# Spare matmuls, two PSUM banks and no pause on GpSimd around the routing and the second attention

## Chip, cores, metric

One core of a Trainium2 chip runs the whole program in one launch. The metric is device microseconds (us) of an execution, taken as the median of several runs. Below, PE is TensorE, DVE is VectorE, ACT is ScalarE, POOL is GpSimd and SP is SyncE, whose queue issues most of the transfers.

## What is computed

Two layers over an input of 16 batches of 250 tokens, 256 features each (4,000 tokens): a tokenizer that is a cosine transform, an attention with 16 heads, a routed layer with one of 8 experts for each token, a retention ("attention1") and a routed layer with 4 of 32 experts for each token beside a shared one.

```python
h = tok(x)                                   # cosine transform, projection, bias
h = h + attn0(layernorm(h))                  # 16 heads of 64, rotary, causal softmax
h = h + ffn0(layernorm(h))                   # idx = argmax(softmax(x @ Wg + bg)); gelu MLP of that expert
h = h + attn1(layernorm(h))                  # q k^T * decay ** distance, times v, times Wo
h = h + ffn1(layernorm(h))                   # top 4 of 32: rows sorted by expert, capacity 256, plus shared MLP
```

## The kernel before

The program runs in five blocks, one after the other, and each engine has a program of its own in each block, written out by hand. Engines meet at semaphores only.

**attention0** (0 to 640 us) walks the batches two at a time; PE, ACT, DVE and POOL are all busy for most of it. DVE also takes the statistics for the coming layernorm: `route_statistics` and `route_moments` (line 755 copies the moments of a batch); after the last batch it adds the epsilon, and ACT takes the root (`root`).

**Routing** (640 to 713 us, the first part of ffn0) takes the 16 batches one at a time. For batch b, DVE normalizes its 250 rows (`norm`, L1077), PE transposes them into PSUM in four transposes (`turn`, L969), ACT copies that to SBUF (`turn_out`, L1036), PE makes the logits of 8 experts in eight matmuls of 8 columns (`logits`, L978), DVE picks the largest (`choose`, L1084 to L1095), PE counts the ranks within each expert in five small matmuls (`ranks`, L986 to L990), DVE turns ranks into row numbers (`place`, L1103 to L1111), and POOL writes the rows to their places in `xs` in DRAM with two indirect transfers (L1178). POOL first runs a one-element addition, called a pause here (L1176). The transposed rows have one PSUM bank (`tps`) and one copy in SBUF (`xT`), so `turn` of a batch waits for the copy of the batch ahead of it, and the copy waits for the logits that read the copy ahead. PE's order is: turn(0), logits(0), turn(1), and then for each b: logits(b+1), ranks(b), turn(b+2). Behind the last batch PE multiplies out weights for attention1 (L1005 to L1026, "the fold"), ACT copies them (L1056), and 39 expert tiles follow (713 to 810 us), whose first rows SP loads once the last indirect transfer has landed.

**attention1** (810 to 1056 us) is a pipeline over steps k = -3 to B+1 (B = 16): in step k several batches are in work at once, each in another stage. At its end a batch has been gated (top 4 of 32), and POOL sends it out in eight indirect transfers of about 1.2 us (`scatter`, L1894), behind a pause of its own (L1906), which waits for DVE's L1784 (`rowi_set`). DVE then normalizes the next rows (`scale_second`, L1741), for which PE waits (`c_pT`, L1555). Before its first work here PE clears 44 semaphores that ffn1 uses (L1549 and the line behind it), and SP waits for that (`sems_cleared`) before it loads the rows of batch 5 and the weights of ffn1.

**ffn1** (1059 to 1200 us) takes expert tiles; POOL adds their results into DRAM (L2162), about 1.55 us for one transfer. A last join follows.

The rows of a PE clock column below are the granted TensorE clock: 1.00 is 2.4 GHz, 0.50 is 1.2 GHz.

## Time and profile before

| | us |
|---|---|
| median of 3 runs | 1225.35 (1223.96 to 1227.14) |
| the profiled execution | 1224.72 |
| its span | 1222.9 |
| attention0 / routing / expert tiles / attention1 / ffn1 and join | 640 / 73 / 97 / 246 / 167 |
| busy share of the span: PE / DVE / ACT / POOL | 84% / 64% / 53% / 72% |
| mean granted clock of PE | 0.924 |

The span runs from the first to the last instruction that the trace holds; 1.8 us lie around it. A row of a timeline gives the start, the duration, the engine, the line of the kernel, the operation, what it writes and reads, how many instructions were merged, and in brackets how long the engine sat idle before it and what ended that; "issue" means that the profile shows nothing that it waited for. PEld is PE's loading of weights, which runs beside its matmuls.

### The profile page before, as it was taken

To read this page: it belongs to the slowest core of one execution; us is meant where nothing else is said; L and a number is where in the kernel's file an instruction comes from. 1 tells how busy PE (TensorE), PEld (TensorE's weight loads), DVE (VectorE), ACT (ScalarE), POOL (GpSimd) and SP (SyncE) were. 2 spreads that over 40 slices of the span, in tenths; PEclk is the share of its full clock that TensorE was granted. 3 is DMA by queue.
4 is the path that set the end of the run, shared out by engine and by line. 5 is a ranking of instruction groups with operands and counts; after the bars stand their busy time and mean duration, and the time that the engine had idled before them with its cause. 6 is when DMAs were issued, how large, how long until landed. Compare 5 with 4: busy or idle time off the path is not lost. (4 is left out here: it accounts for less than half of the span.)

```text
span 1222.9 us, 25325 instructions
## 1 busy us (share of the span) xinstructions
PE 1025.6 (84%) x6932; PEld 818.8 (67%) x6933; DVE 784.4 (64%) x3434; ACT 653.1 (53%) x1915; POOL 886.4 (72%) x902
## 2 busy tenths in 40 slices
PE   5679999999999999998878799959999997398840
PEld 3457777777777777777657667737878875286730
DVE  4677778877777877787647644426777766144423
ACT  3267677777777777776751133325766765122200
POOL 0688899988889898889735647731677777488870
PEclk9789999999999999999995589979999998699975
DMA  5100110011111018992009746644886211288869
GB/s 186 34 18 18 54 53 19 34 52 52 52 52 52 9 43 349 417 415 94 1 7 280 183 87 108 110 114 116 257 237 171 49 35 26 58 137 146 146 107 383
DMA packets 102737, 145.57 MB, mean 119 GB/s; under 512 B 27627, under 2 KB 85346, under 8 KB 98444
## 3 DMA queue, kind: packets, MB, share of 16 engines
q1 hardware_dynamic: 67356, 119.23, 29.5%
q0 software_dynamic: 35312, 25.51, 13.0%
q8 instruction: 32, 0.52, 0.2%
q14 instruction: 37, 0.30, 0.1%
HBM read 59.21 MB, written 94.57 MB: 126 GB/s over the span
## 5 line engine op out<-in xcount | busy, mean ns | idle before, releaser
L570 ACT ACTIVATE pr<-sm,nmax 125x125 f32<-125x125 f32 (+1 forms) x512 | 224.6, 443 | 8.7 <-DVE nmax L718 8.5
L837 POOL TENSOR_TENSOR pr<-pr,rinv 125x250 f32<-125x250 f32 (+1 forms) x256 | 203.1, 815 | 16.7 <-DVE rinv L725 16.7
L825 POOL TENSOR_TENSOR rot<-rot,cst 128x500 f32<-128x500 f32 x128 | 149.3, 1167 | 60.2 <-DVE rot L736 58.5
L1894 POOL DMA_INDIRECT xe<-c_xr,c_rowi x128 | 152.7, 1193 | 42.8 <-issue 42.8
L577 ACT COPY prT<-PT 125x750 f32<-125x750 f32 x128 | 100.6, 786 | 132.1 <-PE PT L431 132.0
L718 DVE CUSTOM_DVE_ANT_0 sm<-Sp,cst 125x125 f32<-125x125 f32 (+1 forms) x512 | 150.0, 349 | 30.4 <-issue 28.5
L431 PEld LDWEIGHTS PT<-cst,pr 125*125 125x125 f32 x768 | 93.9, 189 | 52.9 <-issue 51.9
L431 PE MATMUL PT<-cst,pr 125*125 125x125 f32 x768 | 117.2, 289 | 10.1 <-POOL pr L837 10.0
L422 PE MATMUL Sp<-kT,qT 64*125 64x125 f32 (+1 forms) x1024 | 117.7, 349 | 0.4 <-POOL qT L830 0.4
L460 PE MATMUL Pj<-wo,oT 128*125 128x256 f32 x768 | 102.7, 283 | 1.4 <-DVE oT L703 1.4
L460 PEld LDWEIGHTS Pj<-wo,oT 128*125 128x125 f32 x768 | 99.1, 187 | 5.6 <-DVE oT L703 1.6
L444 PE MATMUL O<-prT,v 125*64 125x250 f32 x512 | 82.9, 401 | 17.8 <-DVE oT L703 15.8
L570 ACT ACTIVATION_READ_ACCUMULATOR pr<-sm,nmax 125x1 f32 x512 | 97.1, 190 | 0.0
L736 DVE STREAM_SHUFFLE rot<-gen 128x500 f32<-128x500 f32 x128 | 92.6, 723 | 0.0
L830 POOL TENSOR_TENSOR qT<-qT,rot 128x500 f32<-128x500 f32 x64 | 82.0, 1281 | 5.0
L410 PE MATMUL gen<-zA,wA 128*128 128x250 f32 x256 | 78.3, 328 | 6.8 <-DVE rot L736 5.7
L830 POOL TENSOR_TENSOR kT<-kT,rot 128x500 f32<-128x500 f32 x64 | 80.2, 1252 | 5.0
L422 PEld LDWEIGHTS Sp<-kT,qT 64*125 64x125 f32 x1024 | 66.7, 186 | 22.8 <-issue 21.8
L1397 POOL DMA_INDIRECT ys<-b_yo,b_ydest x39 | 60.8, 1558 | 19.9 <-POOL b_scrap L1396 17.3
L411 PE MATMUL gen<-zB,wB 128*128 128x250 f32 x256 | 67.0, 284 | 0.0
L2021 PE MATMUL d_pgu<-d_xT,ffn_wgu 128*128 128x256 f32 x256 | 62.1, 386 | 0.0
L725 DVE RECIPROCAL rinv<-sums 125x4 f32<-125x4 f32 x128 | 22.2, 173 | 55.0 <-ACT pr L570 54.1
(282 smaller groups left out, 2476.1 us busy)
## 6 DMA issues: line engine op xcount, KB each, us to landing
xs<-wraw SPq DMA_DIRECT2D x32, 1024.0 KB, 23.6
xe<-wraw SPq DMA_DIRECT2D x16, 530.0 KB, 5.2
ffn_x<-xe SPq DMA_DIRECT2D x32, 265.0 KB, 3.3
ffn_wgu<-in_L_ffn_w_gate_up_dram SPq DMA_DIRECT2D x32, 256.0 KB, 5.3
xin<-in_x_dram SPq DMA_DIRECT2D x16, 500.0 KB, 4.1
b_xg<-xs SPq DMA_DIRECT2D x39, 128.5 KB, 2.5
acc<-wraw SPq DMA_DIRECT2D x9, 512.0 KB, 6.0
b_w<-in_L_ffn_W_dram SPq DMA_DIRECT2D x16, 256.0 KB, 5.6
```

What stands on the lines that cost most here:

```text
L422: mm = pe.matmul(S[0:HT, hd, at:at + HT * (it + 1)], qT[r, s.par, t, at:at + HT], kT[r, s.par, t, 0:HT * (it + 1)], start=True, stop=True)
L431: mm = pe.transpose(PT[0:HT, hd, HT * j:HT * j + HT], pr[:, t % 2, hd, HT * j:HT * j + HT], ident[0:HT, 0:HT])
L444: pe.matmul(bank[HD * hd:HD * hd + HD, at:at + N], v[:, s.par, 0, hc], prT[:, hd, 0:N], start=True, stop=False)
L460: mm = pe.matmul(P[0:HT, D * it:D * it + D], oT[:, x_part, grp % 2, c, HT * it:HT * it + HT], wo[:, y_part, 2 * grp + c, :], start=(grp + ...
L570: e = act.activation(pr[:, t % 2, hd, c], sm[:, t % 2, hd, c], ACT.Exp, bias=nmax[:, t % 2, it, hd:hd + 1], scale=-1.0, accum_out=sums[:, ...
L577: act.copy(prT[:, :, :], PT[0:HT, :, 0:3 * HT]).then_inc(pt_out, 1)
L718: e = dve.tensor_tensor_reduce(sm[:, t % 2, hd, c], S[0:HT, hd, c], cst[0:HT, C_MASK + HT * (1 - it):C_MASK + N], -HD ** -0.5, 3e38, ALU.a ...
L736: dve.stream_shuffle(rot[:, k % 2, :], gen[bank][:, 0:2 * N], [(i + 16) % 32 for i in range(32)]).then_inc(emptied[bank], 1)
L825: pool.tensor_tensor(turned, turned, cst[:, C_SIN:C_SIN + N].unsqueeze(1).broadcast_to([128, 2, N]), ALU.mult).then_inc(rot_set, 1)
L830: pool.tensor_tensor(to, to, turned, ALU.add).then_inc(roped, 1)
L837: e = pool.tensor_tensor(part, part, rinv[:, t % 2, :, it:it + 1].broadcast_to([HT, 2, HT * (it + 1)]), ALU.mult)
L1894: pool.indirect_dma_start(xe[:, :], bass.IndirectOffsetOnAxis(ap=rowi[:, q, it, c:c + 1], axis=0), xr[:, q, it, :], None, bounds_check=E * ...
```

## The change

In attention0 `route_moments` of a batch moves from the end of one step of DVE to place 1 of the step after the next, and epsilon and root of the last batch move two places later.

In the routing, `xT` and the PSUM bank of the turns are doubled (`tps` and `pX[0]`, the tiles `b_tps` and `b_pxT`), DVE normalizes and PE turns three batches ahead where it was two, and ACT's loop is unrolled. PE gets extra matmuls whose results nobody reads (`fillers`: 128x256 in f32, into a spare bank): eight at its start and four behind each of the 13 turns in the loop. POOL's pause is gone.

In attention1, SP clears the 44 semaphores where PE did, at step 0. PE runs 11 fillers there, and 24 at its end, once `o_added` shows the last batch's product used and POOL has issued four of the last batch's eight transfers (`nearly_dispatched`). POOL's pause is gone here too.

```diff
@@ -612,7 +612,7 @@
                             tok_out(s, n, s.b + 2)
                     if isinstance(s.b, int) and s.b == 0 and t in (1, 2):
                         weights_high(t - 1)
-                    if isinstance(s.b, int) and s.b == B and t == 2:
+                    if isinstance(s.b, int) and s.b == B and t == 4:
                         root(act, g, 0, NT - 2, 1)
 
             st = Start()
@@ -777,9 +777,9 @@
                         invert_sums(s, t)
                         if t == 5 and within(before.b):
                             route_statistics(before)
-                        if t == 7 and within(before.b):
-                            route_moments(before)
-                    elif t == 0:
+                    if t == 1 and within(before.before().b):
+                        route_moments(before.before())
+                    if isinstance(s.b, int) and s.b == B and t == 2:
                         dve.wait_ge(g.mv_kept, B - 1)
                         dve.tensor_scalar(g.rstd[:, 0:NT - 2], g.mv[:, 0:NT - 2, 1], EPS, None, ALU.add).then_inc(g.eps_done, 1)
                     if isinstance(s.b, int) and s.b == 0 and t in (2, 3):
@@ -888,7 +888,7 @@
         xn = sb("b_xn", [HT, SLOTS, 2, XW])
         stats = sb("b_stats", [HT, 2, 6])
         mv, rstd = g.mv, g.rstd
-        xT = sb("b_xT", [128, DC, N])
+        xT = sb("b_xT", [128, 2, DC, N])
         lg = sb("b_lg", [HT, 2, E0])
         top = sb("b_top", [HT, 2, 8])
         topi = sb("b_topi", [HT, 2, 8], U32)
@@ -929,6 +929,7 @@
         tps, lps, rps = ps("b_tps"), ps("b_lps"), ps("b_rps")
         pX, pA, pB = [ps("b_pxT"), tps], [rps, ps("b_pA")], [ps("b_pB"), lps]
         pF, pR = ps("b_pF"), ps("b_pR")
+        turned_x = [tps, pX[0]]
         block = ctx.enter_context(nc.Block())
 
         g.ATTENTION1_IN = 16 * 9
@@ -963,10 +964,10 @@
         def _(pe):
             def turn(b, slot):
                 pe.wait_ge(ln_done, b + 1)
-                wait_for(pe, t_out, b)
+                wait_for(pe, t_out, b - 1)
                 for c in range(DC):
                     for it in range(2):
-                        mm = pe.transpose(tps[:, N * c + HT * it:N * c + HT * it + HT],
+                        mm = pe.transpose(turned_x[b % 2][:, N * c + HT * it:N * c + HT * it + HT],
                                           xn[:, slot, it, 128 * c:128 * c + 128], ident[0:HT, 0:HT])
                 mm.then_inc(t_full, 1)
 
@@ -975,7 +976,7 @@
                 wait_for(pe, lg_out, b)
                 for it in range(2):
                     for c in range(DC):
-                        mm = pe.matmul(lps[0:HT, E0 * it:E0 * it + E0], xT[:, c, HT * it:HT * it + HT],
+                        mm = pe.matmul(lps[0:HT, E0 * it:E0 * it + E0], xT[:, b % 2, c, HT * it:HT * it + HT],
                                        wgate[:, c, :], start=(c == 0), stop=(c == DC - 1))
                 mm.then_inc(lg_full, 1)
 
@@ -989,16 +990,23 @@
                 pe.matmul(rps[:, 2 * E0:3 * E0], g.onesb[:, :], hot[:, 0, :], start=True, stop=False)
                 pe.matmul(rps[:, 2 * E0:3 * E0], g.onesb[:, :], hot[:, 1, :], start=False, stop=True).then_inc(rank_full, 1)
 
+            def fillers(n):
+                for _ in range(n):
+                    pe.matmul(pR[:, 0:256], ident, cst[:, 0:256], start=True, stop=True)
+
             pe.wait_ge(gate_in, 48)
+            fillers(8)
             turn(0, 0)
+            turn(1, 1)
             logits(0)
-            turn(1, 1)
+            turn(2, 2)
             for b in range(B):
                 if b + 1 < B:
                     logits(b + 1)
                 ranks(b)
-                if b + 2 < B:
-                    turn(b + 2, (b + 2) % SLOTS)
+                if b + 3 < B:
+                    turn(b + 3, (b + 3) % SLOTS)
+                    fillers(4)
             pe.wait_ge(g.attention1_in, g.ATTENTION1_IN)
             for c in range(DC):
                 for r in range(DC):
@@ -1031,14 +1039,13 @@
         def _(act):
             def turn_out(b):
                 act.wait_ge(t_full, b + 1)
-                if not (isinstance(b, int) and b == 0):
-                    act.wait_ge(lg_full, b)
-                act.copy(xT[:, :, :], tps[:, 0:2 * N].rearrange("p (c n) -> p c n", c=DC)).then_inc(t_out, 1)
+                wait_for(act, lg_full, b - 1)
+                act.copy(xT[:, b % 2, :, :], turned_x[b % 2][:, 0:2 * N].rearrange("p (c n) -> p c n", c=DC)).then_inc(t_out, 1)
 
             turn_out(0)
             turn_out(1)
             root(act, g, NT - 2, NT, 2)
-            with act.Fori(2, B) as b:
+            for b in range(2, B):
                 turn_out(b)
             def chunks(bank):
                 return bank[:, :].rearrange("p (c e) -> p c e", c=DC)
@@ -1126,21 +1133,23 @@
                 return e
 
             row_number(0)
-            then(row_number(1))
+            row_number(1)
+            then(row_number(2))
             norm(0)
             norm(1)
+            norm(2)
             statistics(B - 1)
             dve.memset(shift[:, E0:E0 + 1], -4.0 * E0 * XROWS)
             dve.memset(caps[:, 0:TILES0], float(E0 - 1))
             dve.memset(caps[:, TILES0:2 * TILES0], float(E0 * XROWS - 128))
             dve.tensor_copy(fill_row[:, :], tcst[:, C_BASE0:C_BASE0 + E0])
-            for slot in range(2, SLOTS - 1):
+            for slot in range(3, SLOTS - 1):
                 row_number(slot)
             then(row_number(SLOTS - 1))
             for b in range(B):
                 choose(b)
-                if b + 2 < B:
-                    norm(b + 2)
+                if b + 3 < B:
+                    norm(b + 3)
                 place(b, b % SLOTS)
 
             dve.wait_ge(counted, B)
@@ -1173,7 +1182,6 @@
         def _(pool):
             def scatter(b, slot):
                 pool.wait_ge(row_set, b + 1)
-                pool.tensor_tensor(scrap[0:1, 8 + b:9 + b], scrap[0:1, 2:3], scrap[0:1, 3:4], ALU.add)
                 for it in range(2):
                     pool.indirect_dma_start(xs[:, :], bass.IndirectOffsetOnAxis(ap=rowi[:, slot, it:it + 1], axis=0),
                                             xn[:, slot, it, :], None, bounds_check=E0 * XROWS - 1,
@@ -1475,10 +1483,10 @@
 
         pT, pG, pv, psc, po, psm, pgu = ps("pT"), ps("pG"), ps("pv", 2), ps("psc"), ps("po"), ps("psm"), ps("pgu")
 
-        zeroed, sems_cleared = sem("c_zeroed"), sem("c_sems_cleared")
+        zeroed, nearly_dispatched = sem("c_zeroed"), sem("c_nearly_dispatched")
         y_in = g.y_in
         stat3, mv3, eps3, norm3, shifted = sems("stat3 mv3 eps3 norm3 shifted")
-        powered, log_set, paused = sem("c_powered"), sem("c_log_set"), sem("c_paused")
+        powered, log_set = sem("c_powered"), sem("c_log_set")
         t3_full, t3_out, g_full, g_out, v_full, v_out = sems("t3_full t3_out g_full g_out v_full v_out")
         dec_exp, dec1, dec2, dec_set, ln_set, wgt_set, wgm_set = sems("dec_exp dec1 dec2 dec_set ln_set wgt_set wgm_set")
         s_full, s_out, o_full, o_added = sems("s_full s_out o_full o_added")
@@ -1516,7 +1524,8 @@
             def step(s):
                 k = s.k
                 if k == 0:
-                    sp.wait_ge(sems_cleared, 1)
+                    for held in g.ffn1_sems.values():
+                        sp.sem_clear(held)
                 if k + 5 < B:
                     fetch_rows(sp, g, ys, k + 5)
                 if s.gone:
@@ -1545,9 +1554,11 @@
                 pe.matmul(psm[0:HT, 2 * E:3 * E], g.onesb[:, 0:HT], hots[:, 0, :], start=True, stop=False)
                 pe.matmul(psm[0:HT, 2 * E:3 * E], g.onesb[:, 0:HT], hots[:, 1, :], start=False, stop=True).then_inc(rank_full, 1)
 
-            for s in g.ffn1_sems.values():
-                pe.sem_clear(s)
-            pe.sem_inc(sems_cleared, 1)
+            def fillers(n):
+                for _ in range(n):
+                    pe.matmul(po[:, 0:256], ident, cst[:, 0:256], start=True, stop=True)
+
+            fillers(11)
 
             def turn(dst_full, src):
                 for c in range(DC):
@@ -1639,6 +1650,9 @@
                     mm.then_inc(sdn_full, 1)
 
             run_steps(pe, step)
+            pe.wait_ge(o_added, B)
+            pe.wait_ge(nearly_dispatched, 1)
+            fillers(24)
 
         @block.scalar
         def _(act):
@@ -1902,9 +1916,9 @@
                 k = s.k
                 if s.gone:
                     pool.wait_ge(rowi_set, 4 * k - 4)
-                    wait_for(pool, paused, k - 2)
-                    pool.tensor_tensor(scrap[0:1, 6:7], scrap[0:1, 2:3], scrap[0:1, 3:4], ALU.add).then_inc(paused, 1)
                     scatter(s.slot(2), 0)
+                    if k == B + 1:
+                        pool.sem_inc(nearly_dispatched, 1)
                     scatter(s.slot(2), 1)
 
             run_steps(pool, step)
```

PE at the start of the routing, before. `b_tps` and `b_pxT` are PSUM banks for transposed rows, `b_lps` holds logits and `b_rps` ranks:

```order
L969 MATMUL b_tps<-cst,b_xn 128x125 x4
L978 MATMUL b_lps<-wgate,b_xT 125x8 x4
L969 MATMUL b_tps<-cst,b_xn 128x125 x4
L978 MATMUL b_lps<-wgate,b_xT 125x8 x4
L986 MATMUL b_rps<-b_hot,upb 125x8
L987 MATMUL b_rps<-b_hot,upb 125x8
L988 MATMUL b_rps<-b_hot,onesb 125x8
L989 MATMUL b_rps<-b_hot,onesb 128x8
L990 MATMUL b_rps<-b_hot,onesb 128x8
L969 MATMUL b_tps<-cst,b_xn 128x125 x4
```

The same place after the change, where `b_pR` is what the fillers write:

```order
L995 MATMUL b_pR<-cst 128x256 x8
L970 MATMUL b_tps<-cst,b_xn 128x125 x4
L970 MATMUL b_pxT<-cst,b_xn 128x125 x4
L979 MATMUL b_lps<-wgate,b_xT 125x8 x4
L970 MATMUL b_tps<-cst,b_xn 128x125 x4
L979 MATMUL b_lps<-wgate,b_xT 125x8 x4
L987 MATMUL b_rps<-b_hot,upb 125x8
L988 MATMUL b_rps<-b_hot,upb 125x8
L989 MATMUL b_rps<-b_hot,onesb 125x8
L990 MATMUL b_rps<-b_hot,onesb 128x8
L991 MATMUL b_rps<-b_hot,onesb 128x8
L970 MATMUL b_pxT<-cst,b_xn 128x125 x4
```

Eight fillers stand ahead of the first turn, three turns stand ahead of the first ranks in place of two, and turns alternate between two banks; behind the last row shown come the first four fillers.

PE at the start of attention1, before (`c_pT` holds turned rows, `c_pv` values, `c_pG` products with the folded weights):

```order
L1549 ISA x44
L1555 MATMUL c_pT<-cst,c_xn 128x125 x4
L1581 MATMUL c_pv<-wvo,c_xT 125x257 x4
L1596 MATMUL c_pG<-c_xT,wqk 128x250 x4
L1615 MATMUL c_psc<-c_xT,c_G 125x125 x2
```

And after:

```order
L1559 MATMUL c_po<-cst 128x256 x11
L1566 MATMUL c_pT<-cst,c_xn 128x125 x4
L1592 MATMUL c_pv<-wvo,c_xT 125x257 x4
L1607 MATMUL c_pG<-c_xT,wqk 128x250 x4
L1626 MATMUL c_psc<-c_xT,c_G 125x125 x2
```

The 44 clears left PE's queue, and eleven fillers stand ahead of the first turn in their place.

## Rows read from the trace of the kernel before

**Rows 1.** Busy time by stretch: start and end, length, engines, PE clock, DMA share, GB/s.
```profile
640.00:713.00 73.00, 58.05 (x296) 49.03 (x296) 51.29 (x313) 11.38 (x24) 42.44 (x49) 0.53 0.76 206
```

**Rows 2.** The same view in short stretches of the routing.
```profile
642.00:644.00 2.00, 1.33 (x13) 1.17 (x12) 1.93 (x22) 0.58 (x1) 0.00 (x0) 1.00 0.96 309
645.00:647.00 2.00, 1.99 (x11) 1.99 (x12) 1.06 (x5) 0.27 (x2) 0.00 (x0) 0.50 0.88 284
...
660.00:700.00 40.00, 33.07 (x178) 29.19 (x178) 29.27 (x176) 6.16 (x13) 27.56 (x31) 0.50 0.81 220
...
712.00:713.00 1.00, 0.58 (x2) 0.00 (x0) 0.00 (x0) 0.38 (x1) 0.00 (x0) 0.67 0.63 156
```

**Rows 3.** Timeline of one batch of the routing, PE and ACT (start, duration).
```profile
650.90 1.07 PE L969 MATMUL b_tps<-cst,b_xn 125*128 125x125 f32 x4
...
652.01 0.58 ACT L1036 COPY b_xT<-b_tps 128x500 f32<-128x500 f32 x1 [3.24 <-PE b_tps L969]
...
652.64 1.85 PE L978 MATMUL b_lps<-wgate,b_xT 128*125 128x8 f32 x8 [0.67 <-ACT b_xT L1036]
...
654.27 0.23 PEld L986 LDWEIGHTS b_rps<-b_hot,upb 125*125 125x125 bf16 x1
...
654.72 1.07 PE L969 MATMUL b_tps<-cst,b_xn 125*128 125x125 f32 x4
```

**Rows 4.** POOL's two transfers in that timeline.
```profile
653.19 1.24 POOL L1178 DMA_INDIRECT xs<-b_xn,b_rowi  x1 [0.68 <-issue]
...
654.74 1.22 POOL L1178 DMA_INDIRECT xs<-b_xn,b_rowi  x1 [0.30 <-issue]
```

**Rows 5.** Timeline of PE: eight matmuls of the fillers' shape, in the fold and in ffn1.
```profile
708.96 3.62 PE L1026 MATMUL b_pF<-woT,wraw 128*128 128x256 f32 x8
...
1068.06 1.89 PE L2021 MATMUL d_pgu<-d_xT,ffn_wgu 128*128 128x256 f32 x8
```

**Rows 6.** Timeline of the routing's first batches, PE.
```profile
641.55 0.62 PE L969 MATMUL b_tps<-cst,b_xn 125*128 125x125 f32 x4 [2.38 <-DVE b_xn L1077]
...
647.09 1.07 PE L969 MATMUL b_tps<-cst,b_xn 125*128 125x125 f32 x4
```

**Rows 7.** Timeline of POOL in attention1: a pause and first transfers.
```profile
953.72 0.28 POOL L1906 TENSOR_TENSOR c_scrap<-c_scrap 1x1 f32<-1x1 f32 x1 [0.36 <-DVE c_xr L1784]
954.56 1.21 POOL L1894 DMA_INDIRECT xe<-c_xr,c_rowi  x1 [0.56 <-issue]
...
1043.06 1.21 POOL L1894 DMA_INDIRECT xe<-c_xr,c_rowi  x1 [0.19 <-issue]
```

**Rows 8.** Timeline of DVE in attention1, around POOL's first transfers.
```profile
849.50 1.14 DVE L1741 TENSOR_SCALAR c_xr<-h,c_mv,c_rstd 125x256 f32<-125x256 f32 x2
...
863.60 0.73 DVE L1741 TENSOR_SCALAR c_xr<-h,c_mv,c_rstd 125x256 f32<-125x256 f32 x2
...
953.46 0.17 DVE L1784 TENSOR_TENSOR c_xr<-c_e,c_einv 125x8 f32<-125x8 f32 x1
```

**Rows 9.** Timeline of attention1's start, SP's queue, ACT and PE.
```profile
813.57 0.41 SPq L1513 DMA_DIRECT2D c_swg<-fn_shared_w_gate_up_dram  x1
...
816.07 1.09 ACT L1681 ACTIVATE c_xn<-h,c_shift,c_rstd 125x256 f32<-125x256 f32 x2 [0.23 <-DVE c_shift L1793]
...
819.12 1.09 PE L1555 MATMUL c_pT<-cst,c_xn 125*128 125x125 f32 x4 [13.84 <-issue]
820.87 3.79 PE L1581 MATMUL c_pv<-wvo,c_xT 128*125 128x257 f32 x8 [0.67 <-ACT c_xT L1712]
```

**Rows 10.** Timeline of attention1's end and ffn1's start, POOL and PE.
```profile
1053.55 1.19 POOL L1894 DMA_INDIRECT xe<-c_xr,c_rowi  x1 [0.30 <-issue]
...
1061.37 3.40 PE L2021 MATMUL d_pgu<-d_xT,ffn_wgu 128*128 128x256 f32 x8
...
1069.49 1.62 POOL L2162 DMA_INDIRECT out_dram<-d_yo,d_dest  x1 [0.57 <-issue]
```

**Rows 11.** One line's instructions: count, shortest/median/longest ns, first and last start.
```profile
L755 DVE COPY route_mv<-route_mv x15: 502/1020/1128, 132.2 to 631.0; 125x4 f32 x12, 125x4 f32<-125x4 f32 x3
```

## The prediction

> **What bounds the kernel now.** I read the stretches first, then the routing's timeline, then the two ends of attention1. The routing is 73 us long at a mean PE clock of 0.53 [rows 1]. In the short stretches the reader sees where the routing's clock goes: 1.00 up to 644 us, 0.50 in 645 to 647 and in all of 660 to 700, and rising again only in 712 to 713 [rows 2], behind an unbroken run of 256-column matmuls in the fold, of which the last eight alone took 3.62 us [rows 5]. It fell after turns of 0.62 us each [rows 6] and small logits, thin work beside attention0's. At 0.50 one batch of the routing is a ring: turn at 650.90, copy at 652.01, logits at 652.64, ranks loading at 654.27, next turn at 654.72 [rows 3]. That is a period of 3.82 us, and PE or the copy it waits for is on it all the way. POOL needs less: two transfers of 1.24 and 1.22 with 0.30 between them, and 0.68 ahead of the first [rows 4], 3.4 with its pause left out. In attention1 POOL is the tightest: eight transfers, then a pause that waits for DVE, 0.36 idle, 0.28 pause, 0.56 to the next transfer [rows 7].
>
> **The fillers and banks of the routing.** The second bank and copy take the copy out of PE's ring: a turn no longer waits for the copy of the batch just ahead. PE is then bound by its own work. At half clock that is, from [rows 3], 1.63 for the logits (652.64 to 654.27), 0.45 for the ranks (654.27 to 654.72), and the turn: 1.07 long, but the logits row is 1.85 long where the next work begins after 1.63, so a row overlaps the next by about 0.2; I take 0.95 (bounds 0.85 and 1.07). Together 3.03. Four fillers at half clock cost 4 x 0.425 = 1.70 by [rows 10] (eight in 3.40), or 1.81 by [rows 5] (eight in 3.62); I take 1.72, since in a run without end the last one's tail is not paid each time. The new period would be 4.75 against 3.82, so +0.93, over 13 batches +12.1 (bounds 0.72 and 1.14 a batch, +9.4 and +14.8). The last batches have no fillers; there POOL's pair sets the pace at about 3.3, which gives back 0.5 x 3 = -1.5. The eight fillers at the start run at full clock, 1.89 for eight as in [rows 5], from about 640 to 641.9, where the first turn began at 641.55 [rows 6]: +0.4. The last pair on POOL starts without its pause: -0.6, between 0 and the 0.68 ahead of a transfer. Sum at half clock: 12.1 - 1.5 + 0.4 - 0.6 = **+10.4**.
>
> At full clock the same PE work is about half of 3.03 plus 4 x 0.236, 1.5 + 0.94 = 2.5, and POOL sets the pace: 1.24 + 0.30 + 1.22 and a gap of 0.30 to 0.68 [rows 4], 3.06 to 3.44; I take 3.25 in the middle, as no row shows a first transfer without a pause ahead of it. That is -0.57 over 15 batches, -8.5, and with +0.4 and -0.6 **-8.7**.
>
> **Which clock.** So the sign rests on whether PE stays at 1.00 past the start. The eight fillers end at about 642. Behind them PE has three turns, two sets of logits and one of ranks, as before but with one more turn, and the first four fillers stand behind turn(3). That turn needs norm(3), which DVE does only after choosing for batch 0; in the trace of before the first turn behind the first choice came at 647.09 [rows 6], and nothing in the change makes that choice earlier, as DVE now has three batches to normalize ahead of it. So there are some five microseconds of thin work from 642 to 647, and a stretch of the same thin work from 640 is what the clock fell after [rows 2]. Once low, I expect it to stay low: fillers are 1.72 of 4.75 us, and the rise in [rows 2] came behind a run in which such matmuls filled PE. For holding speaks that the thin stretch begins two microseconds later, and that turn(2) lies in its middle. I take the fall as likelier, 5 to 3.
>
> **Attention0.** `route_moments` is a copy of 1.02 us at most times [rows 11], with two small operations; it moves within a DVE queue whose slot it leaves and takes again. PE's period there is long, and the epsilon and root have to be done only by the routing's start. What hides it is PE's and POOL's work beside DVE; without that cover the 1.02 us would show in full at the last batch, whose moments now stand later, and twice at worst: 0, between -2 and +2.
>
> **Pause on POOL in attention1.** Now L1784 ends at 953.63 [rows 8], the pause runs 953.72 to 954.00 and the transfer starts at 954.56 [rows 7], 0.93 after L1784. Without a pause the transfer can't start before 0.30 after its data, if the pitch of transfers holds, nor need it be later than 0.65, which is 0.93 less the pause's 0.28. The gain is 0.28 to 0.63 for a batch that waits; where POOL does not wait the gap was 0.19 behind the pause [rows 7], and little is gained. Some ten batches wait in the steady part. DVE's next work starts off the same transfers, so part of it comes back: I take 0.4 x 10 = **-4**, between -2 and -6.
>
> **Start of attention1.** The rows were ready at 817.16 (816.07 + 1.09) and PE's first turn ran at 819.12, behind the clears [rows 9]. SP began the block at 813.57 [rows 9]; if PE begins near 814, eleven fillers at 0.425 are 4.7 us, to 818.7: 0.4 sooner. They also end the half clock earlier, and the turn and the first products (1.09 and 3.79, [rows 9]) then cost about half: 0.4 + 0.5 + 1.9 = 2.8, **-3** and here a bit for the products behind them, between -0.5 (the clock still low) and -4. SP's clears fall ahead of loads that are needed far later; what covers them is five batches of rows already in flight. If that cover failed, SP would be late by at most the 5.5 us that PE had for them (813.57 to 819.12).
>
> **End of attention1.** POOL's last transfer starts at 1053.55 [rows 10]; four ahead of it, at 1.5 each (1.21 and 0.30), is 1047.6, so the 24 fillers start near 1048 to 1049, and 24 x 0.425 = 10.2 us ends them by 1058 to 1059, about where ffn1 starts; they run beside POOL's last transfers. If they raise the clock, the first eight products of ffn1 take 1.89 in place of 3.40 [rows 5, 10] and POOL's first transfer there, at 1069.49 [rows 10], comes 1.5 to 2 sooner; if they end late, they eat that. **-1.2**, between -2 and +0.3. This assumes POOL's line of transfers follows its first one.
>
> **Sum.** Against the profiled execution's own 1224.72: +10.4 + 0 - 4 - 3 - 1.2 = +2.2, 1226.9; the median stands 0.6 above that execution, within what single executions differ by (1223.96 to 1227.14), so the forecast stays at 1227. With the bounds of the five terms taken together as if independent its own range is 1221 to 1232.
>
> **Rivals.** *The clock holds, or comes back early.* 1224.72 - 8.7 - 4 - 3 - 1.2 = 1207.8, some 1208; 1204 to 1216 with a part of the routing at half clock. For it: sets of fillers in each batch, and only one thin stretch ahead of them. Against it: that stretch, and [rows 2]. It decides at the first four fillers, near 647.
>
> *The pause was of use, and the time goes up.* L1741 took 0.73 for its two halves with POOL between transfers, but 1.14 when POOL's first transfer had started [rows 8], and PE waits for its result. With the transfer 0.28 to 0.63 sooner, its start moves from 954.56 to 953.9 to 954.3, where L1741's second half runs (953.54 to 954.27 now). Then the batch pays up to 0.41 on the path to PE and the -4 turns into 0 to +4, say +2: 1224.72 + 10.4 + 2 - 3 - 1.2 = 1232.9, some 1233. It decides at whether the transfer starts ahead of L1741's second half. The Trainium skill, "GPSIMD Engine Reference", section "8. Key points", says that GpSimd shares its SBUF interfaces with VectorE and contends with VectorE's instructions in a 2-port mode or with two SBUF inputs; by that rule the pause kept the two apart and its removal hurts, and the trace's 1.14 against 0.73 agrees with it at the one place where the two met. Against this rival: the second half has mostly begun by then, and a running one need not wait.
>
> **How the numbers follow.** The half-clock forecast gets 0.50, the held or recovered clock 0.36, the useful pause 0.14. A measurement can tell about 0.3%, 3.7 us, from no change. Under 1221.7 lie the whole second case and a tenth of the first: 0.36 + 0.05 = 0.41. Over 1229.0 lie a quarter of the first and most of the third: 0.13 + 0.12 = 0.25. 0.34 is left between. The range goes from 1207, which leaves out about a third of the second case, to 1233, which leaves out half of the third.
>
> **What would show it.** Right, if the clock is 0.50 from about 645 to 700, the pitch of turns is near 4.75 and four fillers lie in each, and POOL's first indirect transfer is about where it was and its last some ten us later. Wrong, if the clock stays at 1.00 behind 647 and the pitch is near 3.2: then it is the second case. In attention1 the gap between L1784 and the next transfer should fall from 0.93 to 0.3 to 0.65, L1741 should stay at 0.73 (1.14 would be the third case), the first turn should run near 818.6 less the routing's shift, and the first products of ffn1 should take 1.9.

## The result, and the profile after

1219.13 us (median of 6, 1217.8 to 1219.83) against 1224.41 in the same series: 0.9947 of the kernel before, interval 0.9932 to 0.9963. On another chip, beside the experiments, it was 0.9939 (0.9915 to 0.9963). So the change is faster by some 6 us, where 1227 was forecast. The profiled execution took 1217.8, its span is 1216.0 (1222.9 before). Executions differ by several us at the very beginning, so stages are compared below by distances within one trace. Such distances differ between executions too: in two traces whose routing is unchanged (the kernel before, and the first experiment) POOL's last transfer came 68.4 and 70.0 us behind attention0, and in five whose routing is that of the change 62.8 to 67.5.

| distance, us | before | after | difference |
|---|---|---|---|
| start to the end of attention0 (DVE's last sum) | 639.90 | 636.27 | -3.63 |
| to the end of POOL's last transfer of the routing | 68.40 | 64.47 | -3.93 |
| to the first expert tile on PE | 5.16 | 7.55 | +2.39 |
| expert tiles, to POOL's last transfer there | 95.54 | 96.17 | +0.63 |
| to POOL's first transfer of attention1 | 40.24 | 38.41 | -1.83 |
| to the end of its last | 205.49 | 205.29 | -0.20 |
| to PE's first turn of ffn1 | 4.87 | 4.75 | -0.12 |
| to POOL's first transfer of ffn1 | 9.88 | 10.07 | +0.19 |
| rest of the span | 153.39 | 152.98 | -0.41 |

The clock of the routing, in the view by stretches of the changed kernel (answers to [rows 2]): it fell near 645, as forecast, and came back near 648, which was not.

```profile
642.00:644.00 2.00, 1.86 (x16) 1.62 (x16) 1.28 (x11) 0.72 (x2) 0.00 (x0) 1.00 0.95 285
...
645.00:648.00 3.00, 3.00 (x10) 2.49 (x9) 2.08 (x15) 0.58 (x1) 1.43 (x1) 0.50 1.06 358
648.00:649.00 1.00, 1.00 (x8) 0.90 (x6) 0.00 (x0) 0.00 (x0) 0.70 (x1) 0.83 1.09 350
660.00:690.00 30.00, 29.48 (x225) 27.14 (x223) 25.34 (x151) 5.37 (x11) 21.64 (x18) 1.00 0.81 206
```

PE is busy for 29.48 of the 30 us from 660 to 690. Its timeline says why (answers to [rows 3, 5]):

```profile
649.64 0.63 PE L970 MATMUL b_tps<-cst,b_xn 125*128 125x125 f32 x4
650.10 1.89 PE L995 MATMUL b_pR<-cst 128*128 128x256 f32 x8
651.83 0.94 PE L979 MATMUL b_lps<-wgate,b_xT 128*125 128x8 f32 x8
...
652.91 0.65 PE L970 MATMUL b_pxT<-cst,b_xn 125*128 125x125 f32 x4
```

Four fillers are eight rows and 1.89 us, not 0.94: each of these f32 matmuls of the program stands as two in the trace (a transpose stands as one). The rows of [rows 5, 10], "x8", were four matmuls of the program, and so were the logits' eight.

Around the end of the routing (SP's queue, POOL and PE):

```profile
661.94 40.47 SPq L961 DMA_DIRECT2D ys<-h  x32
...
699.52 1.22 POOL L1186 DMA_INDIRECT xs<-b_xn,b_rowi  x1 [0.30 <-issue]
...
706.00 1.47 SPq L1226 DMA_DIRECT2D b_xg<-xs  x3
...
708.29 0.66 PE L1251 MATMUL b_pxT<-cst,b_xg 128*128 128x128 f32 x2 [4.43 <-DMA b_xg<-xs]
```

POOL ended at 700.74, but SP was issuing copies of h to `ys` until 702.41; the first tile came at 708.29. Before, SP's copies ended at 698.55, ten us ahead of POOL. Counted from the end of attention0 they ended 58.7 us behind it before and 66.1 after, so this queue became slower while POOL's became faster.

Attention1: a batch without POOL's pause, the start, and the end (POOL, DVE, ACT and PE; answers to [rows 7, 9, 10]).

```profile
945.89 1.19 POOL L1908 DMA_INDIRECT xe<-c_xr,c_rowi  x1 [0.30 <-issue]
...
947.18 0.17 DVE L1798 TENSOR_TENSOR c_xr<-c_e,c_einv 125x8 f32<-125x8 f32 x1
...
948.27 1.19 POOL L1908 DMA_INDIRECT xe<-c_xr,c_rowi  x1 [1.19 <-DVE c_xr L1798]
```

```profile
809.06 6.53 PE L1559 MATMUL c_po<-cst 128*128 128x256 f32 x22 [8.33 <-PEq L869]
...
811.52 1.09 ACT L1695 ACTIVATE c_xn<-h,c_shift,c_rstd 125x256 f32<-125x256 f32 x2 [0.23 <-DVE c_shift L1807]
...
815.42 0.59 PE L1566 MATMUL c_pT<-cst,c_xn 125*128 125x125 f32 x4
...
1031.07 12.07 PE L1559 MATMUL c_po<-cst 128*128 128x256 f32 x48 [3.03 <-POOLq L1921]
1052.91 1.94 PE L2026 MATMUL d_pT<-cst,ffn_x 128*128 128x128 f32 x8 [9.77 <-PEq L1422]
1054.67 3.59 PE L2035 MATMUL d_pgu<-d_xT,ffn_wgu 128*128 128x256 f32 x8
```

The transfer starts 0.92 us after DVE's L1798 ends (947.35 to 948.27); with the pause it was 0.93. The first rows are ready at 812.61, and PE turns them at 815.42, behind its fillers. The fillers at the end ran from 1031 to 1043, ten us too early, and ffn1's first products took 3.59, where they had taken 3.40.

### The profile page after: what moved, and what is told of

Its sections match the earlier page's. It is cut to its first block and busy times, and to the rows that moved or that the text cites. A ratio compares the mean times of both kernels' runs of the same rounds, so it can differ in the third digit from the quotient of the medians.

```text
span 1216.0 us, 25613 instructions
## 1 busy us (share of the span) xinstructions
PE 1044.0 (86%) x7122; PEld 837.7 (69%) x7123; DVE 767.9 (63%) x3434; ACT 653.6 (54%) x1915; POOL 879.6 (72%) x870
## 5 line engine op out<-in xcount | busy, mean ns | idle before, releaser
L444 PEld LDWEIGHTS O<-prT,v 125*64 125x64 f32 x512 | 25.8, 135 | 46.4 <-DVE oT L703 14.5
```

What stands on the lines that cost most here:

```text
L444: pe.matmul(bank[HD * hd:HD * hd + HD, at:at + N], v[:, s.par, 0, hc], prT[:, hd, 0:N], start=True, stop=False)
```

## The experiments

Ratios are to the kernel before on the same chip. Stage times are differences of rows in the trace of the run named.

**Attention0 alone**, on the kernel before:

```diff
-                        if t == 7 and within(before.b):
-                            route_moments(before)
-                    elif t == 0:
+                    if t == 1 and within(before.before().b):
+                        route_moments(before.before())
+                    if isinstance(s.b, int) and s.b == B and t == 2:
```

> The kernel before with the attention0 edit alone (moments two steps later, epsilon and root two places later). Theory: in the trace of the change the copy of the moments (L755) fell from 1.02 to 0.17 us and attention0 ended 3.6 us earlier, so this part alone gives about 4 us, 1220 to 1221 us against 1224.4. Rival, as predicted: the copy was hidden, 0 plus or minus 2, and the earlier end came from elsewhere: 1223 to 1226, copies possibly short all the same.

0.9975 (0.9963 to 0.9987), or -3.1 us. Attention0 ended at 636.11. One line's view ([rows 11] had a median of 1020 ns):

```profile
L755 DVE COPY route_mv<-route_mv x15: 170/170/836, 143.3 to 628.4; 125x4 f32 x12, 125x4 f32<-125x4 f32 x3
```

The copy was not wholly hidden. At its new place it takes 170 ns, and about half of the whole gain is from here. By the medians 15 copies became 12.8 us shorter together (15 x 0.85, an estimate), so most of that did lie beside other work. The move of the epsilon and the root was not tried apart from it.

**No fillers in the routing**, and then **POOL's pause back as well**:

```diff
-            fillers(8)
...
-                    fillers(4)
```

> The changed kernel without the routing's fillers (neither the eight nor the four per batch); banks, copies and the missing pause stay. The clock should fall to 0.50 near 645 and stay there. Theory: at half clock PE needs about 3.0 us a batch without the copy in its ring and POOL about 3.35, so the fillers bring little: a pitch of 3.3 to 3.5, and 1218 to 1221 us, the changed kernel's 1219 within 2. Rival: the high clock is what the routing's gain comes from; the pitch goes back to 3.8 and the time rises by 2 to 4 us, 1221 to 1223.

```diff
                 pool.wait_ge(row_set, b + 1)
+                pool.tensor_tensor(scrap[0:1, 8 + b:9 + b], scrap[0:1, 2:3], scrap[0:1, 3:4], ALU.add)
```

> The changed kernel without the routing's fillers and with POOL's pause of the routing put back: of the routing's edits the two banks, the copies and the look-ahead alone remain. From the end of attention0 to the end of POOL's last transfer it took 68.4 us before, 64.5 with the whole change and 64.8 without the fillers. Theory: the banks bring this, as they take ACT's copy out of PE's ring: 65 to 66 us. Rival: leaving out the pause brings it, since POOL starts 0.2 to 0.3 sooner in each batch: 68 us.

0.9930 (0.9911 to 0.9950) without fillers, 0.9928 (0.9903 to 0.9952) with the pause back: neither is slower than the whole change, at 0.50 throughout. The first theory held for the time: the gain is there without fillers and without the high clock. Of what is left, the banks and copies, the third batch ahead and ACT's unrolled loop were not told apart. Its period did not hold, 3.64 in the steady part where 3.3 to 3.5 was expected. What neither theory had is that the pause helps here: 61.9 us to POOL's last transfer, where 65 to 66 or 68 was expected. Without it, POOL and DVE:

```profile
666.74 1.22 POOL L1184 DMA_INDIRECT xs<-b_xn,b_rowi  x1 [0.90 <-DVE b_rowi L1116]
...
668.82 0.62 DVE L1116 CAST b_rowi<-b_row 125x2 uint32<-125x2 f32 x1
...
670.38 1.22 POOL L1184 DMA_INDIRECT xs<-b_xn,b_rowi  x1 [0.90 <-DVE b_rowi L1116]
```

With it:

```profile
666.00 0.18 POOL L1183 TENSOR_TENSOR b_scrap<-b_scrap 1x1 f32<-1x1 f32 x1
666.38 1.23 POOL L1185 DMA_INDIRECT xs<-b_xn,b_rowi  x1 [0.20 <-issue]
...
668.23 0.17 DVE L1116 CAST b_rowi<-b_row 125x2 uint32<-125x2 f32 x1
...
669.53 1.23 POOL L1185 DMA_INDIRECT xs<-b_xn,b_rowi  x1 [0.20 <-issue]
```

In these rows the period is 3.64 against 3.15, over all batches 3.50 against 3.31 (in the last five with the pause every other one is 3.67), and POOL's last transfer comes 64.8 against 61.9 us behind attention0. Without the pause DVE's row numbers fall into POOL's second transfer and end with it (0.62 in place of 0.17), POOL then waits for them, and each batch repeats that. That the pause shortens the stage is shown; that it does so by this path is read from the rows, as no run moves DVE's operations alone. It is the mechanism of the useful pause, in the routing. It did not reach the total: with the pause SP's copies ended 3 us after POOL.

**POOL's pause of the routing back beside the fillers** (the second diff alone):

> The changed kernel with POOL's pause of the routing put back, all fillers in place. Theory: without the pause POOL's transfer starts into VectorE's last operations of a batch (the row numbers took 0.37 and 0.62 where they take 0.17 free), so every second batch found POOL waiting; with it they are done first, and the pitch falls from 3.35 to PE's own 3.2: POOL's last transfer 62 to 63 us behind the end of attention0, 64.5 in the changed kernel. Rival: with the fillers PE alone sets the pitch and the pause adds its own 0.1 to 0.2: 64.5 to 67.

68.4 us to POOL's last transfer, one execution, and its clock stayed low until 655.7. In the steady part POOL's gaps alternate, periods of 3.67 and 3.16, a mean of 3.42 against 3.35. The rival stands: behind four fillers the pause does not help. Most of the 68.4 is the clock's: the next run has no pause in the routing, was low for as long, and took 67.5.

**The pause of attention1 back**:

```diff
                     pool.wait_ge(rowi_set, 4 * k - 4)
+                    wait_for(pool, paused, k - 2)
+                    pool.tensor_tensor(scrap[0:1, 6:7], scrap[0:1, 2:3], scrap[0:1, 3:4], ALU.add).then_inc(paused, 1)
```

> The changed kernel with POOL's pause of attention1 put back. Theory from the two traces: first transfer to last one took 205.5 us before and 205.3 after, so the pause was worth nothing: 1219 plus or minus 1. Rival, as predicted: without it 4 us are gained, so here 1223.

0.9926 (0.9908 to 0.9944), 205.7 us from first to last transfer: nothing. This execution also shows what fillers cost at half clock, as its clock was 0.50 from 645 to 655:

```profile
645.52 1.10 PE L970 MATMUL b_pxT<-cst,b_xn 125*128 125x125 f32 x4 [0.18 <-DVE b_xn L1084]
646.41 3.63 PE L995 MATMUL b_pR<-cst 128*128 128x256 f32 x8
651.75 1.07 PE L970 MATMUL b_tps<-cst,b_xn 125*128 125x125 f32 x4
```

6.23 us for a batch, where 4.75 was priced. POOL's last transfer came 67.5 us after attention0 here, 64.5 in the run of the result. The routing's code is the same in both. In two further executions with that code, of `six_at_start` and of `early_h_copy` below, the clock did not fall at all before the end of the turns, and POOL's last transfer came at 62.8 in both (rows in this order):

```profile
645.00:650.00 5.00, 4.52 (x37) 4.10 (x35) 4.10 (x28) 1.15 (x2) 1.23 (x1) 1.00 1.03 348
645.00:650.00 5.00, 4.52 (x39) 4.13 (x39) 3.85 (x26) 0.82 (x2) 1.43 (x1) 1.00 1.04 352
```

So one code had the clock low for about 3 us (three traces, 64.4 to 64.5), for about 10 (67.5) or not at all (62.8). What decides between them is not shown.

**Two fillers for four**, in two runs:

```diff
-                    fillers(4)
+                    fillers(2)
```

> The changed kernel with two fillers behind each turn of the routing in place of four. In the trace a filler counts as two matmul rows, so two of them are the four rows that the prediction priced at 1.72 at half clock and 0.94 at full. Theory of the prediction with its own amount: behind the first turns the clock falls near 645 and does not come back before the fold, a pitch near 3.9. Rival, from the changed kernel's trace: the clock dips for one step and comes back; PE then needs 2.35 a batch and POOL sets the pitch, 3.1 to 3.3 in place of 3.35.

> Two fillers behind each turn of the routing in place of four, once more, against the changed kernel on the same chip. Theory: four fillers make PE the bound of a batch at full clock (0.79 + 0.23 + 0.47 + 1.73 = 3.2 with a late POOL), two leave POOL as the bound at 3.04, so POOL's last transfer comes 4 to 5 us sooner from the end of attention0; part of that is lost again behind it, where the scattered rows still wait for the DMA engines, and 3 to 5 us are left: 0.990 to 0.992 of the kernel before. Rival: the earlier single run was a lucky one, as attention0's beginning varies by some us: no more than 1 us faster than the changed kernel.

The amount that the prediction meant to price brings the clock back as well (0.50 from 643.1 to 646.5), and POOL then mostly runs without a gap over its 0.30, at a period of 3.04 and with its row numbers ready up to 1.86 us ahead in the middle of the routing, 59.6 and 60.4 us to its last transfer. There DVE's row numbers are stretched as well (0.54), and POOL does not wait for them. The time was 1212.5 once and 0.9925 (0.9896 to 0.9955) when timed, 1 us from the changed kernel's 0.9939 in the same series: the rival, for a reason that it did not name. POOL, SP and PE at the end:

```profile
693.70 1.22 POOL L1186 DMA_INDIRECT xs<-b_xn,b_rowi  x1 [0.30 <-issue]
701.80 1.47 SPq L1226 DMA_DIRECT2D b_xg<-xs  x3
704.04 0.66 PE L1251 MATMUL b_pxT<-cst,b_xg 128*128 128x128 f32 x2 [6.22 <-DMA b_xg<-xs]
```

9.1 us from POOL's end (694.92) to the first tile (9.6 in the timed run), where before it was 5.2.

**The copies of h early**: SP issues those of batches 0 to 12 (`EARLY_H` = 13) at the end of attention0, where DMA is idle:

```diff
+            for b in range(EARLY_H):
+                sp.wait_ge(added, b + 1)
+                for part in PARTS:
+                    sp.dma_start(dram_rows(g.ys, b, part), h_rows(g, b, part)).then_inc(g.h_kept, 16)
...
-            for b in range(B):
+            for b in range(EARLY_H, B):
```

> The changed kernel with the copies of h to ys for batches 0 to 12 issued by SP at the end of attention0, where the DMA engines are idle, in place of the routing; the last three stay. Theory: in the changed kernel the expert tiles begin 5.3 us after POOL's last transfer (before: 2.9) because POOL's scattered rows share the DMA engines with these 4 MB; without them the first tile comes 2 to 4 us sooner: 1215 to 1217 us. Rival: the distance is latency, or the fold and the table load bind: 1219, the first tile not moved by more than 1 us.

0.9940 (0.9918 to 0.9962), no clear gain in the total (1219 us, where 1215 to 1217 was expected), but in the trace the distance is 5.16 again:

```profile
699.60 1.22 POOL L1191 DMA_INDIRECT xs<-b_xn,b_rowi  x1 [0.30 <-issue]
703.79 1.47 SPq L1231 DMA_DIRECT2D b_xg<-xs  x3
705.98 0.42 PE L1256 MATMUL b_pxT<-cst,b_xg 128*128 128x128 f32 x2 [2.08 <-DMA b_xg<-xs]
```

The trace of `six_at_start` is the one to hold beside it: the clock high as here, POOL's last transfer at 62.8 as here, the copies in their old place, and the first tile 7.2 us behind. So the copies are what the faster routing ran into. Whether SP's own issuing or the landing of the rows behind the copies is the last wait was not told apart; both go with the copies.

**Six fillers at the start of attention1, and later ones at its end**:

```diff
-            fillers(11)
+            fillers(6)
```

> The changed kernel with 6 fillers at the start of attention1 in place of 11. In the changed kernel the first rows are ready at 812.6 and PE turns them at 815.4, behind its fillers, with the clock back at 1.00 from 812.2. Theory: the fillers past the clock's rise are pure delay; with 6 of them the first turn comes 1.5 to 2.5 us sooner counted from the block's start and POOL's first transfer of attention1 as much. Rival: the rows or a later wait bind and the first transfer stays within 0.5 us.

```diff
-            pe.wait_ge(nearly_dispatched, 1)
-            fillers(24)
+            pe.wait_ge(scattered[(B - 2) % HELD_ROWS], 16 * 2 * K * (B // HELD_ROWS))
+            fillers(20)
```

> The changed kernel with 20 fillers at the end of attention1 that wait until the rows of the batch before the last have landed, in place of 24 that wait for a count which POOL's program raises. In the changed kernel they ran from 1031 to 1043, ten us ahead of the transfers that they were to accompany, and the clock was at 0.50 again when ffn1 began. Theory: started some 9 us later they keep the clock at 1.00 into ffn1; its first eight products take 1.9 in place of 3.6 and POOL's first transfer comes 1.5 to 2 us sooner counted from the block's start (10.1 us in the changed kernel, so 8.1 to 8.6). Rival: the clock makes no difference there, or they end too late and hold the block's end: 10 us or more.

Six: 36.57 us from the last tile's transfer to POOL's first one of attention1, against 38.41, so 1.84 are given by five fillers fewer (one execution, 1218.3 us). In the three kernels below that have six too it was 36.2 to 37.3; in the traces with eleven it runs from 38.3 to 39.9. Late: the rows landed sooner than thought, the fillers ran 1035.6 to 1046.4 and the clock fell again at 1049.7:

```profile
1050.93 1.94 PE L2024 MATMUL d_pT<-cst,ffn_x 128*128 128x128 f32 x8 [4.56 <-PEq L1422]
1052.69 3.78 PE L2033 MATMUL d_pgu<-d_xT,ffn_wgu 128*128 128x256 f32 x8
```

10.34 to POOL's first transfer: nothing gained, and this run alone decides nothing. With 26 of them, below, the clock was still high at ffn1 in two of three traces.

**All together**: early copies, 6 and 26 fillers around attention1, and in the routing two, none, or none and POOL's pause. The changed kernel ran beside the first two.

> The changed kernel itself, on the chip of the three runs beside it, so that they can be compared with it: 0.994 to 0.996 of the kernel before.

> Two fillers behind each turn, the copies of h to ys for batches 0 to 12 at the end of attention0, 6 fillers at the start of attention1 and 26 at its end behind the landing of the rows of the batch before the last. Theory: with the copies gone from the routing the first expert tile follows POOL's last transfer by about 5.2 us in place of 9.1; the start of attention1 gives 1.8 and its end about 1: 1206 to 1210 us, 0.983 to 0.987 of the kernel before. Rival: the first tile is then held by the fold and ScalarE's copy and table load behind it, and only the last two gains arrive: 0.988 to 0.990.

> The same as the kernel beside it but without any filler in the routing, at half clock. Theory: the clock is worth something only where PE is not filled up by it: without fillers the pitch is 3.6 in place of 3.04, so 4 to 6 us slower than the kernel beside it. Rival: the clock does not matter in the routing, as with four fillers or none: within 1.5 us of it.

> The kernel with early copies of h, 6 and 26 fillers around attention1 and none in the routing, with POOL's pause of the routing put back. Theory: a pitch of 3.15 in place of 3.64 at the same half clock, POOL's last transfer 62 us behind the end of attention0 where it was 65.3, and as the copies no longer stand in the way, the time falls as much: 1210 to 1212 us where it was 1214.6, 0.987 of the kernel before. Rival: the first tile is held by the fold at half clock, and nothing of it arrives: 0.990.

| kernel | ratio (interval) | median | to POOL's last | to first tile |
|---|---|---|---|---|
| changed, again | 0.9939 (0.9915 to 0.9963) | 1219.39 | 64.4 | 7.8 |
| two fillers, together | 0.9891 (0.9845 to 0.9936) | 1212.17 | 62.9 | 5.2 |
| none, together | 0.9900 (0.9871 to 0.9929) | 1214.61 | 65.4 | 5.3 |
| none and the pause, together | 0.9879 (0.9839 to 0.9919) | 1208.70 | 61.9 | 5.2 |

The intervals overlap, so the totals rank neither these three nor, clearly, any of them against the changed kernel. Two fillers had been expected at 0.983 to 0.987 and reached 0.9891, and their clock fell a second time from 665 to 675; none was 2.4 us slower by the medians, between its theory and its rival; with the pause 0.9879 is near the 0.987 expected. In the stages the first tile follows POOL by 5.2 to 5.3 in all three, as in the kernel before. The last has no filler in the routing and runs it at 0.50, and its median is the lowest of all. At ffn1 its clock is at 1.00, and POOL's first transfer comes 8.35 us after PE's first turn (10.07 in the changed kernel). With two fillers in the routing it is 8.36. In the third, with the same 26 fillers, PE stood idle for 2.29 us ahead of ffn1's first turn, the clock was at 0.50 again from 1050 to 1053, the first products took 3.60, and it is 9.96. Rows of the last:

```profile
1043.88 1.06 PE L2028 MATMUL d_pT<-cst,ffn_x 128*128 128x128 f32 x8 [1.18 <-PEq L1426]
1045.52 1.99 PE L2037 MATMUL d_pgu<-d_xT,ffn_wgu 128*128 128x256 f32 x8 [0.58 <-ACT d_xT L2076]
```

## Why the prediction was wrong

It forecast 1227 with the sum +10.4 + 0 - 4 - 3 - 1.2; the two traces of the result have, over the same parts, -1.5 (the routing up to the first tile) - 3.6 - 0.2 - 1.8 + 0.1.

- **The routing's clock, the step that decided the sign.** "Once low, I expect it to stay low" failed. That it falls near 645 was right for the trace of the result. It came back at 648, behind a turn and four fillers without a break, and in two_fillers behind a turn and two. In pause_kept a like turn and four fillers (645.52 to 650.04) did not bring it back until near 655, and in two traces it never fell. So +10.4 was priced for a state that no trace with these fillers kept; the routing up to the first tile got 1.5 shorter.
- **The price of a filler.** 0.425 and 0.236 were prices of a row, and a filler is two rows. At half clock a batch took 6.23 where 4.75 was priced, and at full clock PE, busy for 29.48 of 30 us, all but set the pace: 3.35, where POOL was to set 3.25 beside 2.5 of PE. The code and the rows' counts were both at hand, four matmuls beside "x8".
- **The case of a held clock** had 1208. Its clock was almost what came, and its time was wrong too: -8.7 was priced, -3.9 reached POOL's last transfer and -1.5 the first tile. Where the clock did hold throughout (62.8) it was -5.6 to POOL's last transfer. The routing's end had a second path, SP's copies, which had been done ten us before POOL and now ended 1.7 behind it. The prediction followed the first path alone. And at half clock without fillers POOL's last transfer comes 3.6 sooner than before, 6.5 with the pause, so four fillers and their clock were not what the gain came from.
- **Attention0, "0, between -2 and +2"**: -3.1 in the timed run (-1.6 to -4.5 by its interval) and -3.6 in the trace, outside its bounds but for the interval's near end. A row of 1.02 us for 125x4 numbers was itself a sign: at its new place the same copy takes 0.17. That all of it lay beside other work was claimed, not read.
- **POOL's pause in attention1, -4**: 0, outside its bounds of -2 to -6. A transfer for which POOL has waited starts 0.92 to 0.93 after the last operation of DVE, with a pause or without. The pause ran inside that time, and its 0.28 could not be subtracted.
- **The useful pause** was weighed at the wrong place: L1755 kept its 0.73 in attention1 (947.27), but DVE was held in the routing, where the rival was not looked for: 0.62 against 0.17. Nor was the one place that the prediction gives the only one where the two met: before the change DVE's L1780 and L1782 take 0.16 and 0.15 at 847.8, with POOL idle, and 0.47 and 0.40 at 952.9, where they end with POOL's transfer. The Trainium skill, "GPSIMD Engine Reference", section "8. Key points", states that GpSimd shares its SBUF interfaces with VectorE, with contention for VectorE's instructions in a 2-port mode or with two SBUF inputs. The 0.62 agrees with it, though no trace shows in which mode that operation ran.
- **The start of attention1, -3**: -1.8, inside its bounds. That is at the high end of what the traces give: the distance is 39.5 to 40.2 in the two with attention1 unchanged and a mean of 39.0 in the ten with eleven fillers, so some -0.9. The clock came back as forecast, the eleven fillers took 6.53 where 4.7 was priced, as each is two rows and the later ones ran at full clock, and 1.84 more were to be had with six.
- **Its end, -1.2**: +0.1, inside its bounds, by another cause than the one named. The count that POOL raises is raised by its program, which runs ahead of its transfers: PE was let go at 1031, and the fifth transfer of that batch began at 1042.5.

## What to carry to other kernels

Before pricing an added instruction by a row, count how many rows one instruction of the program makes. When a stage gets shorter, list every queue that must be done at its end, with the time at which each is done now; the second latest bounds the gain, and it can itself become slower, as SP's copies did. An unusually long row for a tiny operation is a hint worth moving it for, and other work beside it does not prove that it is hidden. Look at the same stage in several executions before giving a cause to a difference of two us.

## What was not expected of the hardware

- A one-element addition of 0.18 us on POOL ahead of its transfers made a batch 0.49 us shorter in the middle of the routing without fillers (3.64 to 3.15) and the whole stage 2.9. In the rows, DVE's last operations are then done before the last half of the transfer.
- When POOL has waited, its transfer starts 0.92 to 0.95 us behind the end of the DVE operation that releases it; when it has not, 0.30 behind the transfer ahead, in both stages.
- A semaphore that POOL's program raises between transfers arrives about ten us ahead of the transfers that stand in front of it in the program.
- With the routing at 1.2 GHz and no fillers the program was no slower than with four fillers and mostly 2.4 GHz: 0.9930 against 0.9939 and 0.9947 of the kernel before.
- With one routing code the clock fell for about 3 us, for about 10, or not at all, from execution to execution, and POOL's last transfer moved with it: 64.4 to 64.5, 67.5, 62.8.
